# A DLRM tower on one core: the order of the last stage, and where the last tile's outer products are written

## The chip, the core and the metric

The kernel runs on one core of a Trainium2 chip. The core has five engines that run side by side, each through a list of its own in program order: TensorE (PE in the profile; PEld is its weight load), VectorE (DVE), ScalarE (ACT), GpSimd (POOL) and SyncE (SP, here only DMAs). They meet at semaphores. The metric is the device time of one execution in microseconds (us).

## The reference

For each of 1024 samples 16 rows of 256 numbers are gathered from 16 tables. Three layers follow, each with 16 outputs, and then a small dense net:

```python
def _L0_rec_ref(x, Ws, bs):
    ...
    xk = x
    outs = []
    for i in range(n_layers):
        z = jnp.einsum('bfe,bge->bfge', x, xk).reshape(B_, F_ * F_, E_)
        z = jnp.swapaxes(z, 1, 2)
        z = jnp.einsum('bcl,oc->bol', z, Ws[i]) + bs[i][None, :, None]
        z = jax.nn.relu(z)
        z = jnp.sum(z, axis=-1)
        outs.append(z)
        xk = jnp.broadcast_to(z[:, :, None], (B_, F_, E_))
    return jnp.concatenate(outs, axis=1)
...
h = jnp.concatenate([z, dense_ctx], axis=1)
h = jnp.maximum(h @ W_top1 + b_top1, 0.0)
h = jnp.maximum(h @ W_top2 + b_top2, 0.0)
y = h @ W_top3
```

The first layer multiplies all pairs of embeddings. In layers 1 and 2 `xk` doesn't depend on the last axis, so that they need only a projection of the embeddings (taken once for both layers) times the 16 results of the layer before.

## The kernel before

The 1024 samples are eight tiles of 128. In this text "tile 7" is the last, tiles 6 and 5 are the two before it. For each tile:

- GpSimd gathers rows, TensorE turns them, VectorE and GpSimd write the pair products into `prod`, a ring of slots, and TensorE contracts them in rounds into the two banks `acc`. `relu_bank` (ScalarE) empties a bank five times a tile.
- TensorE's `sum_z0` adds these up (18 products), a copy takes the part sums to `z0_part`, and `fold_z0` folds them. A copy to `h` ends layer 0 (`z0_ready`).
- `turn_pt` (TensorE, four transposes) lays the projection into the bank `p_ps` (`p_ready`). `copy_p` (ScalarE) copies it to `p_sb` for GpSimd, which can't be given the bank.
- `scale_layer` (VectorE; line 700) writes one half of a layer's outer products, eight outputs, into `y`. In the last stage GpSimd's `scale_outputs` (line 389) takes five outputs of a second half. `sum_layer` (ScalarE; line 484) then does relu, bias and sum, one activation for each output, in place. In the last stage VectorE's `share_layer` (line 715) does six of the eight outputs of a second half.
- The dense net: `turn_h`, `top1`, `top2`, `top3` on TensorE (lines 905, 911, 921, 930), with `copy_h`, `relu_hid1`, `relu_hid2`, `copy_score` on ScalarE (lines 493, 498, 504, 510) between them.

The tiles are in flight one behind the other: while tile t's pair products are made, layers 1 and 2 of tiles t-1 and t-2 and the dense net of tile t-3 run beside them. After the loop `finish` on each engine has what is left: layers 1 and 2 of tiles 6 and 7, and the dense nets of tiles 5, 6 and 7. All order is written by hand, engine by engine; nothing is reordered at run time, so that an instruction that waits holds back all behind it on its engine.

`y` is one buffer for all tiles: a second half of tile 7's layer 1 may be written only when the same half of tile 6's layer 2 has been read. That is what the waits for `y_summed` and `y_shared` ahead of layer 1 say. VectorE's first products of tile 7 wait for `z0_ready`, `p_ready` and `p_copied` as well.

The last steps of the program are: tile 7's layer 2 is summed, `turn_h`, `top1`, `top2` and `top3` of tile 7, a copy, and the store of all scores.

Of the kernel before, what the change touches and what calls it, by code (L numbers as in the profile page):

```python
# [13 lines left out]
F = 16  # L14
# [59 lines left out]
POOL_O = 5  # L74

SPLIT = 3
# [32 lines left out]
def build(nc, dense_ctx, ids, tables, W_top1, b_top1, W_top2, b_top2, W_top3, Ws, bs, out):  # L109
    with ExitStack() as ctx:  # L110
# [143 lines left out]
        def late_count(t):  # L254

            return t - (TILES - 2)
# [8 lines left out]
        def tower(t, c):  # L265
# [3 lines left out]
                return (late_banks[2], late_banks[0], acc[0], acc[1])[c][:, 0:P]  # L269
            return mlp_bank(t)[:, c * P:(c + 1) * P]  # L270

        def chunks(t, n, c):

            return n * t + (c + 1 if is_last(t) else n)
# [39 lines left out]
        @block.gpsimd  # L314
        def _(pool):
            pool.memset(ident[:, :], 0.0).then_inc(zeroed, 1)
            pool.wait_ge(zeroed, 1)
            pool.affine_select(out=ident[:, :], in_=ident[:, :], compare_op=ALU.not_equal, fill=1.0,
                               base=0, pattern=[[-1, P]], channel_multiplier=1).then_inc(ident_ready, 1)

            def gather(parity, j):

                for f in (2 * j, 2 * j + 1):
                    pool.indirect_dma_start(  # L324
                        out=rows[:, f, :], out_offset=None, in_=tables[f],
                        in_offset=bass.IndirectOffsetOnAxis(ap=idx[:, parity, f:f + 1], axis=0),
                    ).then_inc(rows_landed[j], 16)

            def multiply(t, parity, j):


                pool.wait_ge(copied, STEPS * t + j + 1)
                n = pool_features(t, parity)[j]
                free_slots(pool, t, j, slots_of(j, (0, 1), range(n)))
                new_x = xt[:, parity, 2 * j:2 * j + 2, :]
                old_x = xt[:, parity, 0:n, :]
                out_ = prod[:, SLOT[j]:SLOT[j] + MAIN[j], :].rearrange("p (f g) e -> p f g e", f=2)[:, :, 0:n, :]
                if n == 1:
                    pool.tensor_tensor(out_[:, :, 0, :], old_x.to_broadcast([P, 2, FE]), new_x,  # L339
                                       ALU.mult).then_inc(pool_mult, 1)  # L340
                else:
                    pool.tensor_tensor(out_, old_x.unsqueeze(1).to_broadcast([P, 2, n, FE]),  # L342
                                       new_x.unsqueeze(2).to_broadcast([P, 2, n, FE]),
                                       ALU.mult).then_inc(pool_mult, 1)

            def multiply_odd(t, parity):

                pool.wait_ge(copied, STEPS * t + STEPS)
                need(pool, rounds_done, N_ROUND * t)
                by_pair = xt[:, parity, :, :].rearrange("p (j two) e -> p j two e", two=2)  # L350
                pool.tensor_tensor(odd[:, :, :], by_pair[:, :, 0, :], by_pair[:, :, 1, :],  # L351
                                   ALU.mult).then_inc(odd_mult, 1)

            def tile(t, parity):
                for j in range(STEPS):
                    if j == 2 and exists(t + 1):

                        pool.wait_ge(idx_loaded[1 - parity], loads(t + 1, 1 - parity))
                    if pool_features(t, parity)[j]:
                        multiply(t, parity, j)  # L360
                    if j == STEPS - 1 and not is_first(t):
                        multiply_odd(t, parity)


                    if exists(t + 1):
                        for g in GATHERED_AT[j]:
                            if is_first(t):

                                pool.wait_ge(turned, g + 1)
                            gather(1 - parity, g)  # L370
                if is_first(t):
                    multiply_odd(t, parity)

            def scale_outputs(t, parity, layer):


                pool.wait_ge(p_copied, late_count(t) + 1)
                if layer == 1:

                    pool.wait_ge(z0_ready, t + 1)  # L380
                else:

                    pool.wait_ge(y_summed, 4 * t + 2)

                pool.wait_ge(y_shared, 2 * late_count(t) + layer - 1)
                a = p_sb[:, :, layer - 1, F - POOL_O:F, :].rearrange("p c o i -> p c (o i)")
                b = h[:, parity, (layer - 1) * F:layer * F]
                out_ = y[:, 1, :, F // 2 - POOL_O:F // 2, :].rearrange("p c o (i g) -> p c (o i) g", g=F)
                pool.tensor_tensor(out_, a.unsqueeze(3).to_broadcast([P, F // 4, POOL_O * 4, F]),  # L389
                                   b.unsqueeze(1).unsqueeze(1).to_broadcast([P, F // 4, POOL_O * 4, F]),  # L390
                                   ALU.mult).then_inc(y_pooled, 1)

            def finish(t, parity):

                scale_outputs(t - 1, 1 - parity, 2)
                scale_outputs(t, parity, 1)
                scale_outputs(t, parity, 2)

            pool.wait_ge(idx_loaded[0], 16)
            for j in range(STEPS):  # L400
                gather(0, j)
            over_tiles(pool, tile)
            finish(TILES - 1, (TILES - 1) % 2)

        @block.scalar
        def _(act):
# [70 lines left out]
            def sum_layer(t, parity, layer, half, first=0, end=F // 2, whole=True):  # L477

                for i in range(first, end):

                    if i == first or is_last(t) and half == 0 and i == F // 4:
                        act.wait_ge(y_ready, scaled(t, layer, half, i))
                    o = layer * F + half * (F // 2) + i
                    last = act.activation(y[:, half, :, i, :], y[:, half, :, i, :], ACT.Relu,  # L484
                                          bias=bias_all[:, o:o + 1], accum_out=h[:, parity, o:o + 1])
                if whole:
                    last.then_inc(y_summed, 1)
# [87 lines left out]
            def finish(t, parity):  # L575
# [4 lines left out]
                relu_hid1(t - 2)  # L580
                relu_bank(t, 3)
                relu_bank(t, 4)
                sum_layer(t - 1, other, 2, 0)
                copy_p(t)
                sum_layer(t - 1, other, 2, 1, end=F // 2 - SHARED)
                relu_hid2(t - 2)
                copy_h(t - 1)
                sum_layer(t, parity, 1, 0)
                sum_layer(t, parity, 1, 1, end=F // 2 - SHARED)
                copy_score(t - 2)  # L590
                relu_hid1(t - 1)
                sum_layer(t, parity, 2, 0)
                relu_hid2(t - 1)
# [16 lines left out]
        def _(dve):  # L610
# [58 lines left out]
            def scale_layer(t, parity, layer, half):  # L669

                if layer == 1 and half == 0:
# [3 lines left out]
                    if is_late(t):  # L675

                        dve.wait_ge(p_copied, late_count(t) + 1)
                if layer == 1:

                    need(dve, y_summed, 4 * t - 1 + half if exists(t - 1) else 0)  # L680
                    if half == 1 and is_last(t):

                        dve.wait_ge(y_shared, 2)
                if layer == 2 and half == 0:

                    dve.wait_ge(y_summed, 4 * t + 2)
# [9 lines left out]
                for i, n in pieces:  # L696
                    o = half * (F // 2) + i
                    a = p_ps[:, :, layer - 1, o:o + n, :].rearrange("p c o i -> p c (o i)")
                    b = h[:, parity, (layer - 1) * F:layer * F]
                    dve.tensor_tensor(y[:, half, :, i:i + n, :].rearrange("p c o (i g) -> p c (o i) g", g=F),  # L700
                                      a.unsqueeze(3).to_broadcast([P, F // 4, n * 4, F]),
                                      b.unsqueeze(1).unsqueeze(1).to_broadcast([P, F // 4, n * 4, F]),
                                      ALU.mult).then_inc(y_ready, 1)

            def share_layer(t, parity, layer):
# [6 lines left out]
                    dve.wait_ge(y_pooled, 2 * late_count(t) + layer - 1)  # L712
                for i in range(F // 2 - SHARED, F // 2):
                    o = layer * F + F // 2 + i
                    last = dve.scalar_tensor_tensor(out=y[:, 1, :, i, :], in0=y[:, 1, :, i, :],  # L715
                                                    scalar=bias_all[:, o:o + 1],
                                                    in1=zero.unsqueeze(1).to_broadcast([P, F // 4, 4 * F]),
                                                    op0=ALU.add, op1=ALU.max, accum_out=h[:, parity, o:o + 1])
# [28 lines left out]
            def finish(t, parity):  # L747
# [4 lines left out]
                share_layer(t - 1, other, 1)  # L752
                scale_layer(t - 1, other, 2, 0)
                scale_layer(t - 1, other, 2, 1)
                share_layer(t - 1, other, 2)
                copy_z0_part(t)
                copy_z0(t, parity)
                scale_layer(t, parity, 1, 0)
                scale_layer(t, parity, 1, 1)
                share_layer(t, parity, 1)  # L760
                scale_layer(t, parity, 2, 0)
                scale_layer(t, parity, 2, 1)
# [8 lines left out]
        def _(pe):  # L771
# [215 lines left out]
            def finish(t, parity):  # L987

                product_round(t, 5)
                product_round(t, 6)  # L990
                odd_round(t)
                turn_pt(t)
                sum_z0(t)
                top2(t - 2)
                fold_z0(t)
                turn_h(t - 1, 1 - parity, t)
                top3(t - 2)
                top1(t - 1)
                top2(t - 1)
                top3(t - 1)  # L1000
# [33 lines left out]
```

## Time and profile before

| | |
|---|---|
| median of 3 runs | 313.88 us (313.78 to 313.9) |
| the profiled execution | 315.8 us, of which its span 314.0 us and 1.8 us around it |
| busy in the span | DVE 287.5, POOL 247.1, PE 239.4, ACT 226.4 us |
| mean granted TensorE clock | 0.962 |

The span runs from the first to the last instruction of the profile; all times in rows below are in us from its start. The granted clock is given as a share: 1.00 is 2.4 GHz and 0.50 is 1.2 GHz.

### The profile page before, as it was taken

To read this page: it belongs to the slowest core of one execution; us is meant where nothing else is said; L and a number is where in the kernel's file an instruction comes from. 1 tells how busy PE (TensorE), PEld (TensorE's weight loads), DVE (VectorE), ACT (ScalarE), POOL (GpSimd) and SP (SyncE) were. 2 spreads that over 40 slices of the span, in tenths; PEclk is the share of its full clock that TensorE was granted. 3 is DMA by queue.
4 is the path that set the end of the run, shared out by engine and by line. 5 is a ranking of instruction groups with operands and counts; after the bars stand their busy time and mean duration, and the time that the engine had idled before them with its cause. 6 is when DMAs were issued, how large, how long until landed. Compare 5 with 4: busy or idle time off the path is not lost.

```text
span 314.0 us, 5638 instructions
## 1 busy us (share of the span) xinstructions
PE 239.4 (76%) x2107; PEld 111.4 (35%) x2107; DVE 287.5 (92%) x161; ACT 226.4 (72%) x698; POOL 247.1 (79%) x188
## 2 busy tenths in 40 slices
PE   0648897789388888789758878679767979886557
PEld 0423233323133245224432344224432354234445
DVE  0699999979999999999999999999999999998770
ACT  1324534358957888797896798797897798988793
POOL 5777798898889988897889888998889799923330
PEclk9999998999979999999999999999999999996957
DMA  4433321211322033202221132203220200000000
GB/s 102 146 109 108 101 69 53 85 37 42 92 69 68 7 97 87 69 16 77 78 85 35 41 95 68 71 4 99 84 72 14 78 26 2 1 2 1 3 0 1
DMA packets 9309, 18.02 MB, mean 57 GB/s; under 512 B 4553, under 2 KB 5121, under 8 KB 9282
## 3 DMA queue, kind: packets, MB, share of 16 engines
q0 software_dynamic: 6144, 16.79, 18.5%
q1 hardware_dynamic: 3138, 0.87, 1.4%
q8 instruction: 17, 0.28, 0.4%
q14 instruction: 10, 0.08, 0.1%
HBM read 17.64 MB, written 0.00 MB: 56 GB/s over the span
## 4 chain that ended last, share of the span: by engine, by line
DVE 40%; issue 16%; POOL 16%; PE 14%; ACT 9%; DMA 3%; DVEq 0%; POOLq 0%
DVE prod L651 20%; POOL rows L324 11%; DVE y L700 10%; DVE prod L654 9%; PE acc L818 7%; ACT y L484 6%; DMA rows<-in_tbl,idx 3%; POOL prod L339 2%; POOL odd L351 2%; PE x_ps L921 2%; PE x_ps L792 2%; DVE y L715 1%; POOL prod L342 1%; PE mlp L885 1%; PE mlp L921 1%
## 5 line engine op out<-in xcount | busy, mean ns | idle before, releaser
L651 DVE TENSOR_TENSOR prod<-xt,x_ps 128x1024 f32<-128x1024 f32 (+10 forms) x48 | 156.7, 3310 | 1.7 <-ACT xt L426 1.7
L324 POOL DMA_INDIRECT rows<-in_tbl,idx x128 | 122.7, 959 | 35.5 <-issue 33.1
L818 PE MATMUL acc<-prod,w 128*32 128x512 f32 x896 | 112.1, 619 | 27.0 <-DVE prod L651 8.0
L484 ACT ACTIVATE y<-y,bias_all 128x256 f32<-128x256 f32 x232 | 114.5, 499 | 3.5 <-DVE y L700 3.4
L426 ACT COPY xt<-x_ps 128x512 f32<-128x512 f32 x64 | 36.6, 583 | 50.6 <-PE x_ps L792 50.5
L700 DVE TENSOR_TENSOR y<-p_ps,h 128x2048 f32<-128x2048 f32 (+2 forms) x34 | 68.9, 2040 | 2.9 <-ACT h L467 1.8
L792 PE MATMUL x_ps<-ident,rows 128*128 128x128 f32 x256 | 42.8, 300 | 24.5 <-DMA rows<-in_tbl,idx 18.7
L818 PEld LDWEIGHTS acc<-prod,w 128*32 128x32 f32 x896 | 27.5, 112 | 81.0 <-issue 70.5
L654 DVE TENSOR_TENSOR prod<-xt,x_ps 128x3072 f32<-128x3072 f32 (+2 forms) x16 | 53.5, 3376 | 0.0
L792 PEld LDWEIGHTS x_ps<-ident,rows 128*128 128x128 f32 x256 | 30.2, 152 | 52.7 <-issue 38.4
L342 POOL TENSOR_TENSOR prod<-xt 128x1024 f32<-128x1024 f32 (+1 forms) x18 | 48.0, 2699 | 0.1
L484 ACT ACTIVATION_READ_ACCUMULATOR y<-y,bias_all 128x1 f32 x232 | 44.4, 191 | 0.0
L351 POOL TENSOR_TENSOR odd<-xt 128x2048 f32<-128x2048 f32 x8 | 36.8, 4594 | 0.0
L435 ACT ACTIVATE diag<-xt 128x1024 f32<-128x1024 f32 x32 | 33.7, 1058 | 0.0
L339 POOL TENSOR_TENSOR prod<-xt 128x512 f32<-128x512 f32 x25 | 32.3, 1290 | 0.4
L445 ACT ACTIVATE relu<-acc,bias_bank 128x512 f32<-128x512 f32 (+1 forms) x40 | 25.9, 651 | 9.1 <-PE acc L818 9.0
L389 POOL TENSOR_TENSOR y<-p_sb,h 128x1280 f32<-128x1280 f32 x3 | 7.1, 2371 | 17.7 <-DVE h L667 7.3
L921 PE MATMUL mlp<-hid,w 128*128 128x128 f32 x80 | 10.3, 281 | 8.6 <-ACT hid L498 8.6
L818 PE MATMUL acc<-diag,w_half 128*32 128x512 f32 x128 | 15.4, 597 | 0.0
L861 PE MATMUL acc<-xt,w 128*32 128x512 f32 x128 | 15.4, 598 | 0.0
L921 PE MATMUL x_ps<-hid,w 128*128 128x128 f32 x48 | 9.9, 390 | 5.5 <-ACT hid L498 5.5
L921 PEld LDWEIGHTS mlp<-hid,w 128*128 128x128 f32 x80 | 9.3, 191 | 11.0 <-ACT hid L498 11.0
(74 smaller groups left out, 138.6 us busy)
## 6 DMA issues: line engine op xcount, KB each, us to landing
rows<-in_tbl,idx POOLq DMA_INDIRECT x128, 2.8
w<-in_W_top SPq DMA_DIRECT2D x1, 512.0 KB
idx<-in_ids SPq DMA_DIRECT2D x8, 8.0 KB, 1.8
w<-in_W_top SPq DMA_DIRECT2D x1, 128.0 KB
h<-in_dense_ctx SPq DMA_DIRECT2D x8, 8.0 KB, 1.8
w_rows<-in_L_rec_Ws SPq DMA_DIRECT2D x1, 48.0 KB
bias_all<-in_L_rec_bs SPq DMA_DIRECT2D x1, 24.0 KB
vec_rows<-in_b_top SPq DMA_DIRECT2D x1, 2.0 KB
```

Source lines behind the costliest of these rows:

```text
L324: pool.indirect_dma_start(out=rows[:, f, :], out_offset=None, in_=tables[f], in_offset=bass.IndirectOffsetOnAxis(ap=idx[:, parity, f:f + 1 ...
L339: pool.tensor_tensor(out_[:, :, 0, :], old_x.to_broadcast([P, 2, FE]), new_x, ALU.mult).then_inc(pool_mult, 1)
L342: pool.tensor_tensor(out_, old_x.unsqueeze(1).to_broadcast([P, 2, n, FE]), new_x.unsqueeze(2).to_broadcast([P, 2, n, FE]), ALU.mult).then_ ...
L351: pool.tensor_tensor(odd[:, :, :], by_pair[:, :, 0, :], by_pair[:, :, 1, :], ALU.mult).then_inc(odd_mult, 1)
L426: act.copy(xt[:, parity, 2 * j:2 * j + 2, :], x_ps[j % XBANKS][:, :, :]).then_inc(copied, 1)
L484: last = act.activation(y[:, half, :, i, :], y[:, half, :, i, :], ACT.Relu, bias=bias_all[:, o:o + 1], accum_out=h[:, parity, o:o + 1])
L651: dve.tensor_tensor(out_, a, b, ALU.mult).then_inc(dve_mult, 1)
L654: dve.tensor_tensor(out_[:, feature, :, :], xt[:, parity, g0:g1, :], b, ALU.mult).then_inc(dve_mult, 1)
L700: dve.tensor_tensor(y[:, half, :, i:i + n, :].rearrange("p c o (i g) -> p c (o i) g", g=F), a.unsqueeze(3).to_broadcast([P, F // 4, n * 4, ...
L792: last = pe.transpose(x_ps[j % XBANKS][:, f, half * P:(half + 1) * P], rows[:, 2 * j + f, half * P:(half + 1) * P], ident[:, :])
L818: last = pe.matmul(acc[ACC_OF_BANK[k]][32 * c:32 * c + 32, 0:cols], weights[:, half, :], groups[c][:, :, half * P:(half + 1) * P], start=( ...
L921: last = pe.matmul(tower(t, m), w2[:, c, m * P:(m + 1) * P], hid1[:, c, :], start=(c == 0), stop=(c == H1 // P - 1))
```

## The change

Only `finish` and what it calls are touched; the loop over tiles runs as before.

- TensorE: `sum_z0(7)` goes ahead of `turn_pt(7)`, and `fold_z0(7)` follows them, all three ahead of `top2(5)`. `top3(5)` goes ahead of `turn_h(6)`.
- VectorE: `share_layer` of tile 6's layer 2 goes behind tile 7's first layer-1 products.
- ScalarE: `copy_p(7)` is put after three of the eight sums of tile 6's layer 2, first half; `relu_hid2(5)` moves behind the first half of tile 7's layer 1; `copy_h(6)` moves from ahead of tile 7's layer 1 to behind it and `copy_score(5)`.
- Tile 7's outer products are written to slots 0 to 15 (layer 1) and 16 to 31 (layer 2) of `prod` in place of `y` (`y_of`), which are no longer read by then. The waits for `y` ahead of layer 1 are dropped for tile 7, GpSimd's too.

```diff
+        def y_of(t, layer):
+            if is_last(t):
+                flat = prod[:, 16 * (layer - 1):16 * layer, :].rearrange("p s e -> p (s e)")
+                return flat.rearrange("p (h c o e) -> p h c o e", h=2, c=F // 4, o=F // 2)
+            return y[:, :, :, :, :]
...
# gpsimd, scale_outputs
                     pool.wait_ge(y_summed, 4 * t + 2)
-
-                pool.wait_ge(y_shared, 2 * late_count(t) + layer - 1)
+                    pool.wait_ge(y_shared, 2 * late_count(t) + 1)
...
# scalar, finish
-                sum_layer(t - 1, other, 2, 0)
+                sum_layer(t - 1, other, 2, 0, end=SPLIT, whole=False)
                 copy_p(t)
+                sum_layer(t - 1, other, 2, 0, first=SPLIT)
                 sum_layer(t - 1, other, 2, 1, end=F // 2 - SHARED)
+                sum_layer(t, parity, 1, 0)
                 relu_hid2(t - 2)
-                copy_h(t - 1)
-                sum_layer(t, parity, 1, 0)
                 sum_layer(t, parity, 1, 1, end=F // 2 - SHARED)
                 copy_score(t - 2)
+                copy_h(t - 1)
                 relu_hid1(t - 1)
...
# vector, scale_layer and finish
-                if layer == 1:
+                if layer == 1 and not is_last(t):
                     need(dve, y_summed, 4 * t - 1 + half if exists(t - 1) else 0)
-                    if half == 1 and is_last(t):
-                        dve.wait_ge(y_shared, 2)
...
-                share_layer(t - 1, other, 2)
                 copy_z0_part(t)
                 copy_z0(t, parity)
                 scale_layer(t, parity, 1, 0)
                 scale_layer(t, parity, 1, 1)
+                share_layer(t - 1, other, 2)
...
# tensor, finish
                 odd_round(t)
+                sum_z0(t)
                 turn_pt(t)
-                sum_z0(t)
+                fold_z0(t)
                 top2(t - 2)
-                fold_z0(t)
+                top3(t - 2)
                 turn_h(t - 1, 1 - parity, t)
-                top3(t - 2)
                 top1(t - 1)
```

TensorE's list after its last product round, before the change. `odd` is the last round, `pt` the projection, `relu,fold` is `sum_z0`, `fold,z_part` is `fold_z0`, `hid,w` is `top2`, `ident,h` is `turn_h`, `hid,vec` is `top3`, `h_t,w` is `top1`.

```order
L872 MATMUL p_ps<-ident,pt 128x128 [waits y_ready,pt_copied]
L872 MATMUL p_ps<-ident,pt 128x128 x3
L885 MATMUL mlp<-relu,fold 32x128 [waits score_copied,relued]
L885 MATMUL mlp<-relu,fold 32x128 x17
L921 MATMUL x_ps<-hid,w 128x128 [waits hid1_relued] x4
L921 MATMUL x_ps<-hid,w 128x128 x4
L892 MATMUL mlp<-fold,z_part 128x16 [waits z0_copied]
L905 MATMUL x_ps<-ident,h 128x128 [waits y_shared,y_summed,ctx_loaded0]
L930 MATMUL x_ps<-hid,vec 1x128 [waits hid2_relued] x2
L911 MATMUL x_ps<-h_t,w 128x128 [waits h_copied]
```

The same place in the changed kernel:

```order
L891 MATMUL mlp<-relu,fold 32x128 [waits score_copied,relued]
L891 MATMUL mlp<-relu,fold 32x128 x17
L878 MATMUL p_ps<-ident,pt 128x128 [waits y_ready,pt_copied]
L878 MATMUL p_ps<-ident,pt 128x128 x3
L898 MATMUL mlp<-fold,z_part 128x16 [waits z0_copied]
L927 MATMUL x_ps<-hid,w 128x128 [waits hid1_relued] x4
L927 MATMUL x_ps<-hid,w 128x128 x4
L936 MATMUL x_ps<-hid,vec 1x128 [waits hid2_relued] x2
L911 MATMUL x_ps<-ident,h 128x128 [waits y_shared,y_summed,ctx_loaded0]
L917 MATMUL x_ps<-h_t,w 128x128 [waits h_copied]
```

`fold_z0` has passed `top2(5)`, and `top3(5)`, which waits for `relu_hid2(5)`, now stands ahead of `turn_h(6)` and `top1(6)`.

ScalarE's list from the end of tile 6's layer 2 to the start of tile 7's layer 2, before the change. The rows on `y` are `sum_layer`, `hid2_ready` marks `relu_hid2(5)`, `h_turned` marks `copy_h(6)`, `hid1_ready` marks `relu_hid1(6)`.

```order
L504 ACTIVATE hid<-x_ps,vec 128x128 [waits hid2_ready] x2
L493 COPY h_t<-x_ps 64x128 [waits h_turned]
L484 ACTIVATE y,h<-y,bias_all 128x4x64 [waits y_ready]
L484 ACTIVATE y,h<-y,bias_all 128x4x64 x3
...
L484 ACTIVATE y,h<-y,bias_all 128x4x64
L510 COPY score<-x_ps 1x128 [waits score_ready]
L498 ACTIVATE hid<-x_ps,vec 128x128 [waits hid1_ready] x4
L484 ACTIVATE y,h<-y,bias_all 128x4x64 [waits y_ready]
```

The same place in the changed kernel:

```order
L491 ACTIVATE prod,h<-prod,bias_all 128x4x64 [waits y_ready]
L491 ACTIVATE prod,h<-prod,bias_all 128x4x64 x3
L511 ACTIVATE hid<-x_ps,vec 128x128 [waits hid2_ready] x2
L491 ACTIVATE prod,h<-prod,bias_all 128x4x64 [waits y_ready]
L491 ACTIVATE prod,h<-prod,bias_all 128x4x64
L517 COPY score<-x_ps 1x128 [waits score_ready]
L500 COPY h_t<-x_ps 64x128 [waits h_turned]
L505 ACTIVATE hid<-x_ps,vec 128x128 [waits hid1_ready] x4
```

`copy_h(6)` stood ten sums ahead of `relu_hid1(6)`; now it stands directly ahead of it.

## Rows read from the trace of the kernel before

**Rows 1.** Windows of 10 us: length, busy us by engine, granted clock, DMA.

```profile
280.00:290.00 10.00, 5.86 (x70) 3.31 (x62) 8.75 (x28) 8.12 (x29) 2.37 (x1) 0.71 0.00 1
290.00:300.00 10.00, 4.43 (x31) 3.77 (x31) 6.95 (x18) 7.70 (x33) 3.12 (x2) 0.84 0.01 2
```

**Rows 2.** The chain that ended last: start, us, what, with its count.

```profile
280.60 2.51 DVE y L715 x12
...
287.59 2.28 PE mlp L885 x36
289.87 2.59 PE x_ps L921 x16
...
300.41 4.04 ACT y L484 x16
```

**Rows 3.** Timeline of ScalarE: start, us, [idle before <-releaser].

```profile
283.08 1.07 ACT L445 ACTIVATE relu<-acc,bias_bank 128x512 f32<-128x512 f32 x2
285.52 0.51 ACT L484 ACTIVATE y<-y,bias_all 128x256 f32<-128x256 f32 x1 [1.37 <-DVE y L700]
...
289.47 0.56 ACT L475 COPY p_sb<-p_ps 128x512 f32<-128x512 f32 x1
289.94 0.50 ACT L484 ACTIVATE y<-y,bias_all 128x256 f32<-128x256 f32 x1
...
292.50 0.63 ACT L504 ACTIVATE hid<-x_ps,vec 128x128 f32<-128x128 f32 x2 [1.47 <-PE x_ps L921]
293.01 0.25 ACT L493 COPY h_t<-x_ps 64x128 f32<-64x128 f32 x1
294.09 0.51 ACT L484 ACTIVATE y<-y,bias_all 128x256 f32<-128x256 f32 x1 [0.83 <-DVE y L700]
...
299.02 0.24 ACT L510 COPY score<-x_ps 1x128 f32<-1x128 f32 x1
299.17 1.10 ACT L498 ACTIVATE hid<-x_ps,vec 128x128 f32<-128x128 f32 x4
...
306.38 0.26 ACT L493 COPY h_t<-x_ps 64x128 f32<-64x128 f32 x1 [0.30 <-PE x_ps L905]
```

**Rows 4.** Timeline of VectorE, with the same columns.

```profile
283.20 3.15 DVE L700 TENSOR_TENSOR y<-p_ps,h 128x2048 f32<-128x2048 f32 x2
...
289.92 0.29 DVE L660 COPY z_part<-mlp 128x128 f32<-128x128 f32 x1 [0.94 <-PE mlp L885]
292.63 0.17 DVE L667 COPY h<-mlp 128x16 f32<-128x16 f32 x1 [2.42 <-PE mlp L892]
292.83 3.22 DVE L700 TENSOR_TENSOR y<-p_ps,h 128x1024 f32<-128x1024 f32 x3
...
299.15 3.22 DVE L700 TENSOR_TENSOR y<-p_ps,h 128x1024 f32<-128x1024 f32 x3 [0.51 <-ACT y L484]
```

**Rows 5.** Timeline of TensorE: a product is two records, a transpose one.

```profile
286.50 1.09 PE L872 MATMUL p_ps<-ident,pt 128*128 128x128 f32 x4 [3.11 <-DVE y L700]
287.52 2.35 PE L885 MATMUL mlp<-relu,fold 128*32 128x128 f32 x36
...
293.18 0.60 PE L930 MATMUL x_ps<-hid,vec 128*1 128x128 f32 x4 [0.43 <-ACT hid L504]
293.70 1.16 PE L911 MATMUL x_ps<-h_t,w 64*128 64x128 f32 x8
300.32 3.79 PE L921 MATMUL x_ps<-hid,w 128*128 128x128 f32 x16 [5.47 <-ACT hid L498]
...
306.69 0.71 PE L911 MATMUL x_ps<-h_t,w 64*128 64x128 f32 x4 [0.35 <-ACT h_t L493]
```

**Rows 6.** Windows of 1 us, with the columns of rows 1.

```profile
284.00:285.00 1.00, 0.00 (x0) 0.00 (x0) 1.00 (x1) 0.15 (x1) 1.00 (x1) 0.63 0.00 0
291.00:292.00 1.00, 1.00 (x11) 1.00 (x10) 0.00 (x0) 0.03 (x1) 0.00 (x0) 0.95 0.00 0
298.00:299.00 1.00, 0.00 (x0) 0.00 (x0) 0.64 (x4) 1.00 (x6) 0.00 (x0) 0.50 0.00 0
300.00:301.00 1.00, 0.68 (x3) 0.68 (x4) 1.00 (x2) 0.86 (x5) 1.00 (x1) 0.50 0.00 0
```

More of the change, by code:

```diff
@@ L383, in scale_outputs @@
                     pool.wait_ge(y_summed, 4 * t + 2)
-                pool.wait_ge(y_shared, 2 * late_count(t) + layer - 1)
+                    pool.wait_ge(y_shared, 2 * late_count(t) + 1)
                 a = p_sb[:, :, layer - 1, F - POOL_O:F, :].rearrange("p c o i -> p c (o i)")
                 b = h[:, parity, (layer - 1) * F:layer * F]
-                out_ = y[:, 1, :, F // 2 - POOL_O:F // 2, :].rearrange("p c o (i g) -> p c (o i) g", g=F)
+                out_ = y_of(t, layer)[:, 1, :, F // 2 - POOL_O:F // 2, :].rearrange("p c o (i g) -> p c (o i) g", g=F)
                 pool.tensor_tensor(out_, a.unsqueeze(3).to_broadcast([P, F // 4, POOL_O * 4, F]),
@@ L483, in sum_layer @@
                     o = layer * F + half * (F // 2) + i
-                    last = act.activation(y[:, half, :, i, :], y[:, half, :, i, :], ACT.Relu,
+                    y_t = y_of(t, layer)
+                    last = act.activation(y_t[:, half, :, i, :], y_t[:, half, :, i, :], ACT.Relu,
                                           bias=bias_all[:, o:o + 1], accum_out=h[:, parity, o:o + 1])
@@ L699, in scale_layer @@
                     b = h[:, parity, (layer - 1) * F:layer * F]
-                    dve.tensor_tensor(y[:, half, :, i:i + n, :].rearrange("p c o (i g) -> p c (o i) g", g=F),
+                    dve.tensor_tensor(y_of(t, layer)[:, half, :, i:i + n, :].rearrange("p c o (i g) -> p c (o i) g", g=F),
                                       a.unsqueeze(3).to_broadcast([P, F // 4, n * 4, F]),
@@ L714, in share_layer @@
                     o = layer * F + F // 2 + i
-                    last = dve.scalar_tensor_tensor(out=y[:, 1, :, i, :], in0=y[:, 1, :, i, :],
+                    y_t = y_of(t, layer)
+                    last = dve.scalar_tensor_tensor(out=y_t[:, 1, :, i, :], in0=y_t[:, 1, :, i, :],
                                                     scalar=bias_all[:, o:o + 1],
```

## The prediction

> **What bounds the kernel now.** I read the windows first, then the chain that ended last, then the timelines of the three engines that the chain names. The loop isn't touched, and up to about 280 us of the span both kernels run the same list with the same waits; there VectorE is busy nearly all the time. From 280 us on no engine is full: in the ten microseconds from 290 VectorE is busy 6.95, ScalarE 7.70, TensorE 4.43 [rows 1]. So a chain of waits bounds this end, and only the chain is worth reading.
>
> It goes: six `share_layer` steps of tile 6 (2.51 us), VectorE's products of tile 6, then from 286.5 to 292.5 three things of TensorE one behind the other: `turn_pt`, `sum_z0` and `top2(5)` (the last for 2.59 us) [rows 2, 5]. Then `z0_ready`, tile 7's layer 1 (VectorE from 292.83, ScalarE's sums from 294.09), its layer 2 (VectorE from 299.15, ScalarE's sums from 300.41) and tile 7's dense net [rows 2 to 4]. `top2(5)` is in that chain only because `fold_z0` stands behind it on TensorE: VectorE waited 2.42 us for the fold [rows 4].
>
> TensorE's clock matters here. It fell within 284 to 285 us (mean 0.63), in a stretch without TensorE work; it was back at 0.95 in 291 to 292, after some 4 us of unbroken work; at 298 to 299, in the 5.47 us wait that ends at 300.32, it stood at 0.50, and `top2(6)` began at 0.50 [rows 5, 6].
>
> **The change, part by part.** *Layer 0 ends earlier.* `sum_z0(7)` waits for the last `relu_bank`, which ends at 283.08 + 1.07 = 284.15 [rows 3]. It starts at about 284.25 and takes 2.35 us at the low clock [rows 5], so to 286.60. VectorE's two products end at 283.20 + 3.15 = 286.35 [rows 4], so that neither the wait of `turn_pt` for them nor VectorE's copy of the sums (0.29) is late. `turn_pt` (1.09 less 0.05 of overlap) runs to 287.65, the fold to about 287.9, the copy to `h` (0.17) to 288.1. Layer 1 of tile 7 also needs `copy_p(7)`. ScalarE begins tile 6's sums at 285.52; ten sums take 299.02 - 294.09 = 4.93, so 0.49 each; three end at 287.00, and ScalarE waits 0.70 us for `turn_pt`. `copy_p` holds ScalarE for 0.47 (289.47 to 289.94) and ends after 0.56, at 288.26 [rows 3]. VectorE starts layer 1 at 288.30 in place of 292.83: 4.5 us earlier.
>
> *VectorE's side.* 3.22 for the products, to 291.5; then twelve share steps at 2.51 for six, to 296.6. Layer 2 then waits for ScalarE's sums of layer 1, below.
>
> *ScalarE's side.* From 288.17: five and two sums of tile 6 (3.45), to 291.62; eight of tile 7 (3.94), to 295.56; `relu_hid2(5)` holds ScalarE for 0.51 (292.50 to 293.01 before) and ends after 0.63, at 296.19; two sums to 297.06, their result 0.1 later. VectorE's and GpSimd's layer 2 starts at about 297.2 in place of 299.15: 1.95 us earlier. The old waits of 1.47 and 0.83 us [rows 3] are gone.
>
> *What stands ahead of layer 2's sums.* On ScalarE these are `copy_score(5)`, `copy_h(6)` and `relu_hid1(6)`. Before, `copy_h(6)` ran at 293.01 and `top1(6)` at 293.70 to 294.86, beside VectorE's products and ScalarE's sums; `relu_hid1(6)` found its input ready at 299.17 [rows 3, 5]. Now the whole chain is in the open. `top3(5)` can't start before 296.2, when `relu_hid2(5)` is done; `turn_h(6)` is queued behind it, `copy_h(6)` behind that, then `top1(6)` and `relu_hid1(6)`; and tile 7's layer 2 sums wait behind `relu_hid1(6)`.
>
> TensorE ends `top2(5)` at about 290.5 (287.9 + 2.6) and then has nothing for 5.7 us, as long as the wait after which it stood at 0.50. So I price the chain at that clock, by `top2(6)`: 3.79 for 16 records, 0.237 each [rows 5]. `top3(5)`, four records: 0.95, to 297.20. `turn_h(6)`: one record and the way to ScalarE, 0.45 (0.30 at the full clock by the wait at 306.38 [rows 3]; halved clock on part of it), to 297.65. `copy_h(6)` 0.26 and a start of 0.05 (306.38 to 306.69), to 297.96. `top1(6)`, eight records: 1.90 and 0.15 for the last to drain, to 300.0. `relu_hid1(6)` holds ScalarE for 1.0 (1.10 less the usual overlap), to 301.05. There layer 2's sums begin; before, at 300.41. **They are 0.65 us later**, although their products lie ready since 298.4 (297.2 + 3.22 / 3 or a little more).
>
> No row shows `top1` at the low clock. From below it is 1.16, as at 293.70; from above 8 x 0.27 = 2.2, by the four transposes in 1.09 at 286.50 [rows 5]. I take 2.05, since `top2` has the same shape of output and the same 128 columns.
>
> The Trainium skill has prices for this of its own: FP8 and Floating Point Precision (section TensorE Precision Notes) gives a true fp32 product four passes, and TensorE: Matmul & The Clock Gate (section Wait — 56ns, not 53.3ns?) gives a pass of 128 columns 106.7 ns at 1.2 GHz and about 55.8 ns at 2.4. By these pages the four products of `top1` are issued in an estimated 1.71 us in place of my 1.90, and the sum would be 0.65 - 0.19 = 0.46 us; no run here shows a cold `top1` yet.
>
> *Count it the other way.* Between 285.52 and layer 2's sums ScalarE does the same work in both kernels. It idled 1.47 + 0.83 and 0.2 ahead of 300.41 before, 2.5 us. It idles 0.70 for `turn_pt`, 0.5 around `copy_score` and `copy_h`, and 2.05 for `top1` after: 3.25.
>
> *Edits at nothing.* Writing to `prod`: the same shapes and steps, and its last reader is done before `sum_z0` starts. The dropped waits and GpSimd's earlier start: it isn't waited for. The later `share_layer` of tile 6 delays `turn_h(6)` only to 294.1 (291.5 + 2.51), and that is held to 297.2 by `top3(5)` anyway. `top2(6)` (3.79 at most, from 301.1) ends with the eight sums (301.05 + 4.04 by [rows 2]), so `relu_hid2(6)` is hardly late. No DMA moves.
>
> From there on the two lists are equal, so the 0.65 us reach the end. A later `turn_h(7)` puts a little more of tile 7's dense net at the low clock, 0.05 us. **Sum: +0.7 us.** The profiled execution is 314.0 of span and 1.8 around it, 315.8; it would be 316.5. The runs' median is 313.88, 1.9 below that execution; the same difference gives **314.6 us**.
>
> **The rivals.** *TensorE has its full clock at 296 us* (faster, just). The place is `top3(5)`, `turn_h(6)` and `top1(6)`. At the full clock they cost 0.50 of issue, 0.35 and 1.16: `copy_h` starts at about 297.25 (behind `copy_score`), `top1` ends at 298.7, layer 2's sums start at 299.75, 0.65 earlier than before: 313.2. It decides if the chain of the three takes less than 2.8 us in place of 3.45. For it: the clock's timing may differ between executions. Against it: both long waits of the trace ended at 0.50 and this one is as long.
>
> *Layer 1 starts even earlier*: `sum_z0` and `turn_pt` still at the full clock. `turn_pt` then ends at 286.35 + 0.65 or so, and all is 0.55 earlier: 314.05, inside no change. Against it: the fall at 284 to 285 follows work that isn't touched.
>
> *ScalarE's queue doesn't bind*: the 1.95 us of VectorE's layer 2 come through, 311.9. It would need `relu_hid1(6)` done by 298.4, 0.35 less than even the full clock gives.
>
> *A dearer clock*: the old chain had 2.35 + 1.09 + 2.59 us of TensorE work at mostly the low clock in this execution. Where the unprofiled runs catch less of it, they have less to gain from the new order; up to 0.6 us, and the late tail another 0.1 or so: 315.2.
>
> **How the numbers follow.** A measurement of this kernel can tell about 0.2%, 0.63 us, from no change. The forecast, with its own range of 314.2 to 315.0, has a chance of 0.62, and since the bound lies at 314.5 I count 0.41 of it as slower and 0.21 as no change. The full clock has 0.13 (half of it beyond the bound), the earlier layer 1 0.08, the open queue 0.04, the dearer clock 0.13. Slower 0.54, within 0.2% 0.35, faster 0.11. The range from 313.2 to 315.2 leaves out the open queue and the tails of the two clock cases.
>
> **What would show it.** VectorE's first products into `prod` near 288.3, its layer 2 near 297.2; ScalarE's waits of 0.7 us ahead of `copy_p(7)` and about 2 us ahead of `relu_hid1(6)`; `top1(6)` over 1.9 us at a clock of 0.50; layer 2's sums from about 301. The prediction is wrong if `relu_hid1(6)` finds its input ready, if the clock is 1.00 there, or if `copy_p(7)` waits much longer than 0.7 us.

## The result and the profile after

The changed kernel took 317.18 us (median of 7 runs, 316.56 to 317.74); before took 313.89 us in the 7 runs beside it (313.55 to 315.62). The ratio is 1.0076 (95% interval 1.0053 to 1.0100), that of the two medians 1.0105: slower, as forecast, but by more than three times the forecast 1.0023 (314.6 to 313.88), and outside the range that ended at 315.2. Nearly all executions of before lie between 313.4 and 315.9 us. Five of these 7, among them the 3 that the forecast had, were from the lower end; with more runs the median of before is 315.05 (35 runs), 315.18 (34) and 315.20 (19), so that some 1 us of the 3.3 between the two medians comes from a small sample. Each run below is compared with before on its own chip; the changed kernel itself ran once more beside one group of them.

The profiled execution took 317.18 us, with a span of 315.4: 1.4 more than the profiled execution of before. Windows of the changed kernel, with the columns of [rows 1]:

```profile
280.00:290.00 10.00, 7.72 (x102) 4.63 (x94) 8.62 (x19) 8.91 (x32) 4.54 (x2) 1.00 0.00 1
290.00:300.00 10.00, 3.50 (x13) 2.31 (x13) 9.18 (x30) 7.56 (x32) 2.57 (x2) 0.59 0.01 2
300.00:315.00 15.00, 11.45 (x49) 9.28 (x49) 2.46 (x12) 9.17 (x34) 0.00 (x0) 0.59 0.00 0
...
291.00:292.00 1.00, 0.00 (x0) 0.00 (x0) 1.00 (x6) 1.00 (x6) 0.00 (x0) 0.85 0.02 8
312.00:313.00 1.00, 0.91 (x7) 0.49 (x5) 0.00 (x0) 0.36 (x1) 0.00 (x0) 0.91 0.00 0
```

The clock is full up to 291.7, through all of layer 0; then it falls in TensorE's pause and stays at 0.50 to about 312.2. TensorE in layer 0 (start, us):

```profile
284.55 1.29 PE L891 MATMUL mlp<-relu,fold 128*32 128x128 f32 x36 [0.75 <-ACT relu L451]
286.51 0.63 PE L878 MATMUL p_ps<-ident,pt 128*128 128x128 f32 x4 [0.67 <-DVE y L705]
```

The chain that ended last in the changed kernel (start, us, what):

```profile
287.17 0.59 ACT p_sb L481
287.76 3.45 ACT y L491 x14
291.20 3.93 ACT prod L491 x16
295.13 0.52 ACT hid L511 x2
...
295.69 1.01 PE x_ps L936 x4
296.70 0.42 PE x_ps L911
...
297.15 0.27 ACT h_t L500
...
297.46 2.09 PE x_ps L917 x8
...
299.57 1.14 ACT hid L505 x4
300.71 3.91 ACT prod L491 x16
...
305.27 1.01 PE x_ps L936 x4
...
307.08 1.22 PE x_ps L917 x4
...
309.15 3.46 PE x_ps L927 x16
```

`sum_z0` and `top2(5)`, which [rows 2] had in this stretch, are out of the chain, and so are VectorE's products of tile 7, which stood in it at 292.83 and 299.15. In their place stand ScalarE's list and, from 295.69, `top3(5)`, `turn_h(6)`, `copy_h(6)`, `top1(6)` and `relu_hid1(6)`, each released by the one ahead of it. VectorE and ScalarE in the changed kernel (start, us, idle before):

```profile
287.89 3.22 DVE L705 TENSOR_TENSOR prod<-p_ps,h 128x1024 f32<-128x1024 f32 x3 [0.41 <-ACT p_sb L481]
296.65 3.22 DVE L705 TENSOR_TENSOR prod<-p_ps,h 128x1024 f32<-128x1024 f32 x3 [0.73 <-ACT prod L491]
```

```profile
299.57 1.14 ACT L505 ACTIVATE hid<-x_ps,vec 128x128 f32<-128x128 f32 x4 [2.17 <-PE x_ps L917]
300.59 0.52 ACT L491 ACTIVATE prod<-prod,bias_all 128x256 f32<-128x256 f32 x1
```

Against [rows 4] VectorE begins layer 1 4.94 us and layer 2 2.50 us earlier. ScalarE's sums of layer 2 start at 300.59 against 300.41 [rows 2]: all of it is gone ahead of `relu_hid1(6)`, which waited 2.17 us. From there to the end the changed kernel needs 315.4 - 300.59 = 14.8 us, before 314.0 - 300.41 = 13.6.

### The profile page after: what moved, and what is told of

Read it like the earlier page. It is cut to its first block, busy times and chain, and to the rows that moved or that the text cites. A ratio compares the mean times of both kernels' runs of the same rounds, so it can differ in the third digit from the quotient of the medians.

```text
span 315.4 us, 5636 instructions
## 1 busy us (share of the span) xinstructions
PE 245.0 (78%) x2107; PEld 115.6 (37%) x2107; DVE 287.3 (91%) x161; ACT 226.6 (72%) x698; POOL 246.7 (78%) x188
## 4 chain that ended last, share of the span: by engine, by line
DVE 38%; POOL 17%; issue 16%; PE 14%; ACT 13%; DMA 1%; DVEq 0%; POOLq 0%
DVE prod L659 19%; POOL rows L331 12%; DVE prod L662 10%; DVE y L705 9%; PE acc L824 7%; ACT y L491 5%; ACT prod L491 2%; POOL prod L346 2%; POOL odd L358 2%; ACT xt L432 1%; PE x_ps L798 1%; PE x_ps L927 1%; PE mlp L927 1%; PE x_ps L917 1%; ACT diag L441 1%
## 5 line engine op out<-in xcount | busy, mean ns | idle before, releaser
L491 ACT ACTIVATE y<-y,bias_all 128x256 f32<-128x256 f32 x212 | 104.6, 500 | 1.0 <-DVE y L705 1.0
L705 DVE TENSOR_TENSOR y<-p_ps,h 128x2048 f32<-128x2048 f32 (+1 forms) x28 | 62.4, 2236 | 2.3 <-ACT h L473 1.6
L798 PE MATMUL x_ps<-ident,rows 128*128 128x128 f32 x256 | 44.7, 309 | 22.9 <-DMA rows<-in_tbl,idx 18.7
L798 PEld LDWEIGHTS x_ps<-ident,rows 128*128 128x128 f32 x256 | 31.5, 157 | 51.6 <-issue 37.1
L491 ACT ACTIVATION_READ_ACCUMULATOR y<-y,bias_all 128x1 f32 x212 | 40.8, 193 | 0.0
L927 PE MATMUL mlp<-hid,w 128*128 128x128 f32 x80 | 12.9, 328 | 8.7 <-ACT hid L505 8.7
L927 PEld LDWEIGHTS mlp<-hid,w 128*128 128x128 f32 x80 | 11.7, 233 | 11.1 <-ACT hid L505 11.1
L395 POOL TENSOR_TENSOR prod<-p_sb,h 128x1280 f32<-128x1280 f32 x2 | 4.7, 2368 | 8.7 <-ACT prod L491 6.6
L891 PE MATMUL mlp<-relu,fold 128*32 128x128 f32 x288 | 10.4, 276 | 1.2 <-ACT relu L451 0.7
```

Source lines behind the costliest of these rows:

```text
L491: last = act.activation(y_t[:, half, :, i, :], y_t[:, half, :, i, :], ACT.Relu, bias=bias_all[:, o:o + 1], accum_out=h[:, parity, o:o + 1])
L705: dve.tensor_tensor(y_of(t, layer)[:, half, :, i:i + n, :].rearrange("p c o (i g) -> p c (o i) g", g=F), a.unsqueeze(3).to_broadcast([P, F ...
L798: last = pe.transpose(x_ps[j % XBANKS][:, f, half * P:(half + 1) * P], rows[:, 2 * j + f, half * P:(half + 1) * P], ident[:, :])
```

## The experiments

Theory A: the chain `top3(5)` to `relu_hid1(6)` lies bare behind a long TensorE pause and so runs at 1.2 GHz, in every execution, and tile 7's dense net with it; most executions of before, unlike the profiled one, have layer 0 at the full clock, so that the new order gains less than the sum said. Theory B: the clock has little to do with it, the order of the queues alone. C: the spread of the executions has another cause. D: the ring slots cost time. A "product that nothing reads" below is this, into a bank that no engine uses then (`mlp` ahead of layer 0, else `acc[0]`); it adds work and leaves the results as they are:

```diff
+            def filler(n, bank):
+                for _ in range(n):
+                    pe.matmul(bank[:, 0:P], ident[:, :], ident[:, :], start=True, stop=True)
```

**Before again** (no edit).

> The kernel before, unchanged, profiled once more. Theory A (the profiled execution of before was an unlucky one for TensorE's clock): another execution shows turn_pt and sum_z0 of the last stage at the full clock (0.65 and 1.3 us in place of 1.09 and 2.35), VectorE's layer 1 of tile 7 begins 1.5 to 2 us earlier than 292.83, and the execution takes about 313.9 us in place of 315.8. Theory B (executions differ elsewhere): the last stage looks as before, and the 1.9 us lie in the loop or around the span.

12 runs, median 315.25 us (313.55 to 316.71). The profiled execution took 313.55, a span of 311.7. TensorE, VectorE and ScalarE in it:

```profile
286.38 0.63 PE L872 MATMUL p_ps<-ident,pt 128*128 128x128 f32 x4 [2.02 <-DVE y L700]
286.94 1.29 PE L885 MATMUL mlp<-relu,fold 128*32 128x128 f32 x36
288.15 2.05 PE L921 MATMUL x_ps<-hid,w 128*128 128x128 f32 x16
```

```profile
290.58 3.22 DVE L700 TENSOR_TENSOR y<-p_ps,h 128x1024 f32<-128x1024 f32 x3
296.90 3.22 DVE L700 TENSOR_TENSOR y<-p_ps,h 128x1024 f32<-128x1024 f32 x3 [0.51 <-ACT y L484]
```

```profile
291.84 0.51 ACT L484 ACTIVATE y<-y,bias_all 128x256 f32<-128x256 f32 x1 [0.24 <-DVE y L700]
298.16 0.51 ACT L484 ACTIVATE y<-y,bias_all 128x256 f32<-128x256 f32 x1
```

The same program, 2.3 us less: `turn_pt`, `sum_z0` and `top2(5)` in 0.63, 1.29 and 2.05 us against 1.09, 2.35 and 2.59 in [rows 2, 5], and layer 1 at 290.58 against 292.83, 2.25 us earlier where 1.5 to 2 were expected. Its layer 2's sums start at 298.16, so the changed kernel's are 2.43 us later than these, and the changed kernel's tail, 14.8 against 13.5 us, gives the other 1.3 of the 3.7 us between the two spans. So the profiled execution of before was one with a slow layer 0. That most executions have a quick one, as theory A says, is not shown: of the 88 executions of before beside the experiments 30 took less than 314.0 us, as this one did, and 52 took 314.9 or more; only two of before have a trace.

One more thing can be read here. Against this execution the changed kernel begins layer 1 2.69 us earlier (287.89), but layer 2 only 0.25 (296.65 against 296.90). ScalarE had hardly a wait left to lose: 0.24 us ahead of tile 7's sums, in place of 1.47 and 0.83 in [rows 3].

**The change again** (no edit).

> The changed kernel, unchanged, run again beside the kernel before and profiled once more. Theory A (the new order lays the chain top3(5), turn_h(6), top1(6) bare after a long TensorE pause, so that every execution meets it, and tile 7's dense net, at the low clock): again 316.5 to 317.8 us in all executions, 2 us over the median of before; the clock at 0.50 from about 291 us to near the end. Theory C (the profiled execution was only an unlucky one): a spread of 2 us and more as before has, and a trace in which the clock comes back ahead of tile 7's dense net.

11 runs, median 317.45 us (316.44 to 317.95) beside 315.18 of before: ratio 1.0075 (1.0051 to 1.0099). TensorE in its profile:

```profile
286.32 1.04 PE L878 MATMUL p_ps<-ident,pt 128*128 128x128 f32 x4 [1.01 <-DVE y L705]
...
297.69 2.08 PE L917 MATMUL x_ps<-h_t,w 64*128 64x128 f32 x8 [0.35 <-ACT h_t L500]
...
309.31 3.78 PE L927 MATMUL x_ps<-hid,w 128*128 128x128 f32 x16
```

Another moment of the fall (the clock was low from about 286.4 to 289.8 and again from about 293.2 on, where I expected 291), the same price: `top1(6)` 2.08, and tile 7's `top2` at the low clock throughout. None of the 18 executions of the changed kernel was under 316.4 us, so that nothing speaks for theory C.

**The ring slots alone** (`y_of` and the dropped waits; all lists in the order of before).

> The kernel before with only the ring slots for tile 7's outer products and the dropped waits; all four engines' orders as before. Theory A (writing to the ring costs and gains nothing, the order does all): the median of before, within 0.3 us. Theory D (the ring slots cost something on VectorE, ScalarE or GpSimd): slower by 0.5 us or more, with longer instructions on prod than on y.

Median 315.31 us (12 runs) against 315.18: ratio 1.0007 (0.9981 to 1.0033). Groups by line of this kernel, on `prod` and on `y`:

```profile
L491 ACT ACTIVATE prod<-prod,bias_all 128x256 f32<-128x256 f32 x20 | 9.9, 495 | 0.4 <-DVE prod L704 0.2
...
L491 ACT ACTIVATE y<-y,bias_all 128x256 f32<-128x256 f32 x10 | 4.9, 495 | 0.3 <-DVE y L704 0.3
```

495 ns each on ScalarE, and VectorE's products of a half take 3.22 us and GpSimd's 2.37 on either: D falls. The order does it.

**One part of the order alone:** the kernel before with `copy_h(6)` late.

```diff
 # scalar, finish
                 relu_hid2(t - 2)
-                copy_h(t - 1)
                 sum_layer(t, parity, 1, 0)
...
                 copy_score(t - 2)
+                copy_h(t - 1)
                 relu_hid1(t - 1)
```

> The kernel before with one part of the change alone: copy_h(6) stands behind copy_score(5), directly ahead of relu_hid1(6), on ScalarE; all else as before, layer 1 of tile 7 no earlier. Theory A (the chain copy_h(6), top1(6), relu_hid1(6) in the open costs what the earlier layer 1 gains): layer 2's sums start about 2 us later than in an equal execution of before, top1(6) runs at the low clock for 2.1 us, and the median rises by 2 to 3 us, to 317 to 318. Theory B (the place of copy_h costs little): less than 0.7 us.

Median 318.47 us (8 runs) against 315.20 (19 runs): ratio 1.0089 (1.0060 to 1.0117). VectorE's layer 1 and ScalarE in it:

```profile
292.23 3.22 DVE L700 TENSOR_TENSOR y<-p_ps,h 128x1024 f32<-128x1024 f32 x3
```

```profile
300.97 1.14 ACT L498 ACTIVATE hid<-x_ps,vec 128x128 f32<-128x128 f32 x4 [2.16 <-PE x_ps L911]
301.99 0.52 ACT L484 ACTIVATE y<-y,bias_all 128x256 f32<-128x256 f32 x1
```

The wait of the changed kernel, 2.16 us, from this one line, without the gain of an earlier layer 1: 3.3 us over before, a little above A's 2 to 3, and far from B's "little". From layer 1 to layer 2's sums its trace has 9.76 us (292.23 to 301.99) and 7.58 in both traces of before (292.83 to 300.41, 290.58 to 298.16): 2.18 for the place of the chain. More is lost behind it: the span of 317.2 us ends 15.2 after the start of layer 2's sums, in before 13.6, and here too the clock stays at 0.50 through tile 7's `top1`.

**The chain early:** the changed kernel with tile 6's dense net moved ahead.

```diff
 # scalar, finish
                 sum_layer(t, parity, 1, 0)
+                copy_h(t - 1)
                 relu_hid2(t - 2)
                 sum_layer(t, parity, 1, 1, end=F // 2 - SHARED)
-                copy_score(t - 2)
-                copy_h(t - 1)
                 relu_hid1(t - 1)
+                copy_score(t - 2)
...
 # tensor, finish
                 top2(t - 2)
-                top3(t - 2)
                 turn_h(t - 1, 1 - parity, t)
                 top1(t - 1)
+                top3(t - 2)
```

> The changed kernel with tile 6's dense net earlier: on ScalarE copy_h(6) stands directly behind the first half of tile 7's layer 1 and copy_score(5) behind relu_hid1(6); on TensorE turn_h(6) and top1(6) stand ahead of top3(5). No work is added or removed. Theory A (the exposed chain is what eats the earlier layer 1): relu_hid1(6) waits under 1 us in place of 2.17, layer 2's sums start near 298.6 in place of 300.6, and the time falls by 1.5 to 2 us, to about 315.4; the clock stays low. Theory B (another wait ends last there): the sums of layer 2 still start after 300 us and the time moves by less than 0.5 us.

Median 315.26 us (12 runs), 1.9 under the changed kernel's 317.18, which was not run beside it, and level with before, which was (ratio 1.0014, 0.9993 to 1.0034). Its chain:

```profile
295.17 2.08 PE x_ps L917 x8
...
297.27 1.14 ACT hid L505 x4
...
298.53 3.94 ACT prod L491 x16
...
303.02 0.60 PE x_ps L936 x4
```

Two sums and `relu_hid2(5)` now run beside `top1(6)`, and layer 2's sums start at 298.53, where I expected 298.6. `top1(6)` is still at the low clock, but `top3(6)` is not (0.60 us against 1.01): in this execution, the quickest of the 12, the clock came back for the tail, which I had not expected, and of the 3.2 us between its span (312.2) and the changed kernel's 2.2 lie ahead of layer 2's sums and 1.0 behind. What the clock did there in the other 11 isn't known. By the medians, covering the chain takes the loss away. It does not make the earlier layer 1 pay: layer 2's sums start no earlier than in e1's trace of before (298.16), and the time is that of before. An earlier layer 1 alone, with nothing else moved, was not run.

**The clock in the changed kernel, first try:** 20 products behind `top2(5)`, 4 behind `top1(6)`, 7 ahead of `top3(6)`.

> The changed kernel with products that nothing reads put into TensorE's waits of the last stage: 20 behind top2(5), 4 behind top1(6), 7 ahead of top3(6), all into a bank that is free then. Theory A (the loss is the low clock at top3(5), turn_h(6), top1(6), now in the open, and at tile 7's dense net): the clock stays at 1.00, the three take about 2.2 us in place of 3.85, layer 2's sums start 1.4 us earlier, tile 7's net is 1 to 1.7 us shorter, and the time falls by 2.5 to 3 us, to about 314.2. Theory B (the loss is the order on ScalarE, whatever the clock): at most 0.5 us come back.

Median 314.36 us (12 runs), 2.8 under the changed kernel's 317.18, which was not run beside it, and level with before, which was (ratio 0.9992, 0.9973 to 1.0011). It did not come for the expected reasons in full. The 20 ended 2.08 us ahead of `top3(5)`, the clock fell at about 297.5, and `top1(6)` took 2.02 us. The other products then ran in the chain itself, the 4 at the low clock for 2.00 us, the 7, mostly at the full clock, for 1.56:

```profile
297.38 2.02 PE x_ps L917 x8
299.40 2.00 PE acc L996 x8
...
304.62 1.56 PE acc L996 x14
...
308.48 2.00 PE x_ps L927 x16
```

What came back is the tail: tile 7's `top2` took 2.00 us against 3.46, and the span ends 12.75 us after the start of layer 2's sums (300.45) against 14.8. So the low clock in the tail costs about 2 us against the full one.

**The clock of the chain alone:** 28 products behind `top2(5)`, none elsewhere.

> The changed kernel with 28 such products behind top2(5) only, enough to fill TensorE's pause up to top3(5). Theory A (the chain is dear through its clock, 3.5 us in place of 2.1): the chain runs at 1.00, layer 2's sums start 1.4 us earlier, and the time falls by 1 to 1.5 us, more where the clock also stays up for the tail. Theory B (order alone): no change beyond 0.3 us.

Median 315.85 us (12 runs), 1.6 under the changed kernel on that chip, and level with before (ratio 1.0018, 0.9993 to 1.0043). TensorE and ScalarE:

```profile
288.99 6.42 PE L996 MATMUL acc<-ident 128*128 128x128 f32 x56
295.63 0.60 PE L936 MATMUL x_ps<-hid,vec 128*1 128x128 f32 x4 [0.23 <-ACT hid L511]
...
296.91 1.16 PE L917 MATMUL x_ps<-h_t,w 64*128 64x128 f32 x8 [0.42 <-ACT h_t L500]
```

```profile
298.10 1.14 ACT L505 ACTIVATE hid<-x_ps,vec 128x128 f32<-128x128 f32 x4 [1.25 <-PE x_ps L917]
299.11 0.52 ACT L491 ACTIVATE prod<-prod,bias_all 128x256 f32<-128x256 f32 x1
```

With hardly a pause left the same chain takes 1.5 us less (sums at 299.11 against 300.59), order untouched. In this execution, one of the four near 314.6 us, the clock also came back for the tail, which is 1.0 us shorter; the other eight took 315.7 to 316.7. So the place of the chain and its clock both count: to cover it or to hold its clock brings back most of the loss, and B is out.

**The kernel before with its clock held up:** 11 products behind the last round; and in another kernel 20 behind `top1(6)` and 7 ahead of `top3(6)` as well.

> The kernel before with 11 products that nothing reads in TensorE's wait behind the last round, ahead of turn_pt, and nowhere else. Theory A (before's executions near 315.5 us are those in which the clock falls in that wait and turn_pt, sum_z0 and top2(5) run at 1.2 GHz, as in the profiled execution): these executions go, most lie at 313.3 to 314.6, and the median falls by about 1 us, to 314 or a little under. Theory C (the spread has another cause): two levels, 313.6 and 315.5, as before, and the same median of about 315.1.

> The kernel before with such products in TensorE's waits: 11 behind the last round, 20 behind top1(6), 7 ahead of top3(6). Theory A (most executions of before already have the full clock where it counts, at turn_pt, sum_z0 and top2(5)): the slow executions near 315.6 go away, and the median falls by 0 to 1 us, from the tail's clock alone. Theory B (the clock costs before as much as it does in its profiled execution): the median falls by 2 us or more.

With the 11 alone (behind a wait for tile 6's `z0_ready`, which held nothing up): 314.22 us (12 runs, 313.69 to 315.33) against 315.20, of which 9 of 19 runs lay above 315.33. That is A's direction and size, but the ratio of 0.9987 (0.9964 to 1.0011) doesn't exclude no change, and its profiled execution (314.79) shows layer 1 at 290.62 and a tail at the low clock (`top3(6)` in 1.01 us): layer 0 isn't the only source of the spread. With all three groups: 313.72 us (12 runs, 312.05 to 315.48), ratio 0.9965 (0.9938 to 0.9992). The median fell by 1.3 us, between what A and B expected, and the spread stayed.

**Both remedies:** the chain early, with 18 products behind `top2(5)`, 4 behind `turn_h(6)`, 7 ahead of `top3(6)`.

> Tile 6's dense net early (as in e3_chain_early) and products that nothing reads in TensorE's waits: 18 behind top2(5), 4 behind turn_h(6), 7 ahead of top3(6). Theory A: both losses go, top1(6) takes 1.16 us, top2 of tile 7 about 2.05, and the median is 312 to 313.5 us, 2 us under before. Theory B (the clock costs nothing beside the order): no faster than e3_chain_early, about 315.3.

Median 312.41 us (12 runs, 311.82 to 315.13) against 315.18: ratio 0.9936 (0.9904 to 0.9968), faster than both kernels. TensorE:

```profile
295.12 1.16 PE L917 MATMUL x_ps<-h_t,w 64*128 64x128 f32 x8 [0.48 <-ACT h_t L500]
...
305.22 2.05 PE L927 MATMUL x_ps<-hid,w 128*128 128x128 f32 x16
```

Layer 2's sums start at 297.85, and the tail from there is 12.15 us long. How much of this is the new order is open: the old order with products in its waits had 0.9965 on another chip, and the two intervals overlap.

## Why the prediction was wrong

*ScalarE's queue and the exposed chain: right.* I had `relu_hid1(6)` waiting about 2 us (2.17), `top1(6)` at 2.05 us and 0.50 of the clock (2.08 at 0.50), `copy_h` to `top1` as in the row (297.15 to 297.46). The price by `top2(6)`'s row held. The Trainium skill's price by passes (TensorE: Matmul & The Clock Gate, section Wait — 56ns, not 53.3ns?) is too low here: by it `top1` is issued in an estimated 1.71 us, 0.43 a product, where `top2(6)` took 3.78 for eight, 0.47.

*Layer 1's start: the wrong clock.* I let `sum_z0` and `turn_pt` run at the low clock, since the clock had fallen at 284 to 285. They ran at the full one (1.29 and 0.63 in the profile after), so ScalarE hardly waited for `turn_pt`, and layer 1 began at 287.89 in place of 288.30. That was the rival "layer 1 starts even earlier", to which I gave 0.08. It made layer 2's sums start 0.18 us after those of the profiled execution of before, in place of 0.65. The second profile of the change, with `turn_pt` at 1.04 us, has layer 1 at 288.12.

*The tail: a term that failed.* I gave 0.05 us to a later `turn_h(7)` "at the low clock". It was 1.2 us: in both profiles of the change the clock is at 0.50 through `top3(6)`, `turn_h(7)`, `top1(7)` and nearly all of `top2(7)`, where before had it back ahead of `top3(6)`. `top3(6)` takes 1.01 us after the change and 0.60 before, the first half of `top1(7)` 1.22 against 0.71 [rows 5]. In before's chain:

```profile
305.01 0.60 PE x_ps L930 x4
```

*From the profiled execution to the median: the step that failed most.* "The same difference gives 314.6 us" took the execution at 315.8 as before plus a constant. It was one in which the old order paid the low clock for `turn_pt`, `sum_z0` and a part of `top2(5)`. I named this as the rival "a dearer clock", bounded it at 0.6 us and gave it 0.13; e1's trace shows 2.25 us (layer 1 at 290.58 against 292.83). The order that was to gain from a shorter layer 0 gains next to nothing (0.25 us at layer 2) where that layer is short already, while no execution of the change came in under 316.4 us. Against the profiled execution of before the change cost 1.4 us (the forecast 0.7, less 0.5 for layer 1, and 1.2 more for the tail), against that of e1 2.25 more, 3.7. The medians lie between, 2.3 us on one chip. The 3.3 beside the first result are nearer to the second, since 5 of those 7 executions of before took 313.9 us or less, where 30 of the 88 later ones took less than 314.0; whether that is chance or the chip is not known.

That the direction came out right is in part luck. With layer 1 where it came, the forecast's own sum is about +0.2 us, inside no change; the rest of the loss is the tail, which the sum had at 0.05, and the base, which it took from too few executions. The bare chain itself, which the forecast gave as the cause, is confirmed.

What stays open: why some executions of before have the full clock in layer 0 and others not, how many do, and why it stayed low for 20 us in the change although TensorE had products for 11.45 of the last 15.

## What to carry to other kernels

When a wait is cut, follow what stood in its shadow: here `copy_h` and `top1` ran beside ten sums, and moving one small copy behind them cost 3.3 us by itself, more than the 2.5 us at layer 2 that a layer 1 begun 4.9 us earlier brought at best. A difference worked out from one profiled execution holds only for executions with the same clock: where a chain has TensorE work behind a pause, price it at both levels, in the old order as well as in the new. If such a chain can't be covered, a pause filled with products that nothing reads can help: with a rest of 0.23 us ahead of the chain the clock held here (28 products, 1.6 us back), with one of 2.08 us (20 products) it did not hold through the chain. It has to be tried: in e1 the full clock outlasted a rest of 2.02 us, and products in the chain itself cost 2.00 and 1.56 us.

## What the runs showed of the hardware

The same program took from 313.5 to 317.0 us on one chip (34 executions), with one and the same list of instructions; `sum_z0` took 1.29 us in one profile and 2.35 in another, at granted clocks of 1.00 and 0.50. And some 3.78 us of unbroken products (`top2(6)`) were followed by a full clock in the profiles of before and of e3, and by 0.50 in both of the change and in e9 and e10. Nor does work by itself hold the clock: in e4, before with products in all three waits, it fell at about 293.8, two microseconds into unbroken products, and was back at about 297.2 without a pause between:

```profile
293.00:294.00 1.00, 1.00 (x9) 0.88 (x8) 1.00 (x2) 1.00 (x5) 0.36 (x1) 0.89 0.03 8
294.00:295.00 1.00, 1.00 (x7) 1.00 (x7) 0.91 (x4) 1.00 (x5) 0.00 (x0) 0.50 0.00 0
...
297.00:298.00 1.00, 1.00 (x10) 1.00 (x9) 0.79 (x1) 1.00 (x7) 0.69 (x1) 0.90 0.00 0
```
